# Layer 1's projection: GpSimd adds x and its normalised copy, ScalarE copies the features, and the logits' bias is added for five tiles at a time

## The chip, the cores and the metric

The kernel runs on one core of one Trainium2 chip. The metric is the device time of one execution in microseconds (us), and the time before is the median of three executions. Engines are named TensorE (PE in the trace, PEld for its weight loads), VectorE (DVE), ScalarE (ACT), GpSimd (POOL) and SyncE (SP). A name with a q behind it (DVEq, POOLq, SPq) is an engine's sequencer.

## The reference, cut to what matters

Node features `x` are 3125 x 256 float32. Four graph layers and four expert layers follow each other, and each adds its result to `x`. The change is in the first half of graph layer 1, the part that works on each node alone:

```
x  = x + _L1_gnn_ref(_layernorm(x), edge_index, W1, b1, W2, b2, wa1, ba1, wa2, ba2)

leaky = lambda v: jax.nn.leaky_relu(v, 0.2)
x0_i = leaky(x0 @ W1 + b1)              # x0 is the normalised x
x0_j = leaky(x0 @ W2 + b2)
a1 = x0_i @ wa1 + ba1[0]                # one logit per node
a2 = x0_j @ wa2 + ba2[0]                # one logit per node
att = sigmoid(a1[row] + a2[col])
out = segment_sum(att[:, None] * x0_j[col], row)
return out + x0
```

Three things of it return below: `out + x0` together with the residual means that `x` grows by its normalised copy; `x0_j`, the features, is kept for the second half; and each logit gets a bias.

## The kernel before

The 3125 nodes are 25 tiles (`T`) of 128 (`P`), taken in five turns (`G`) of five tiles (`U`). `x` and the features `y` stay in SBUF for all tiles (`keep_x` and `keep_y` in the trace). The function `project` makes the first half of a layer. Layers 0, 1 and 2 use it, each with its own `finish_steps`; layer 1's are in `project_gate`, whose weights W1 and W2 stand side by side, so that one product is 512 columns wide.

Statistics of all tiles come first (`node_stats`). Then the engines run a pipeline over the tiles, each engine with a queue in the order of the code, tied by semaphores:

- VectorE normalises tile t into `xn` (L410), and in the same step collects tile t-2: it adds the bias of the projection to the product while it moves it from PSUM to `y_turn` (L422), adds `xn` to `x` (L427), and calls the layer's `tile` function. For layer 1 that is the leaky ReLU in place (L1863), two dot products with `wa1` and `wa2`, each with an accumulator that is read out (L1867), two one-column additions of the logit bias (L1871), and a copy of the second 256 columns to `y` (L1872).
- TensorE turns tile t (L371) and then makes the product of tile t-1 (L359), four matmuls of 128x512 in float32.
- ScalarE copies the turned tile from PSUM to `xT` (L394), and does nothing else here.
- GpSimd has no work in `project`, and SyncE loads weights and the first blocks of the next half's matrix (L283).

`turns` writes the first and the last turn out (called static below) and puts the three in the middle into a hardware loop, in which tile numbers are computed in registers. `ago(g, k, n)` names the turn and the place of the tile n steps ago. `xn`, `y_turn`, `tmp` and `sums` have one slot for each of the five places k, so a slot is written again five tiles later; `SLOT` and `BACK` do the same for three PSUM buffers.

After the last tile VectorE waits for `y_made`, `added` and `tile_done`, signals `finished`, TensorE turns the row of logits (L380), VectorE copies it and SyncE stores it (L341). Then all engines meet, and the second half (`gate`) begins by loading that row.

Of the kernel before, what the change touches and what calls it, by code (L numbers as in the profile page):

```python
# [13 lines left out]
T = -(-N // P)  # L14
# [56 lines left out]
def turns(eng, body, last=G):  # L71

    body(0)
    with eng.Fori(1, last - 1) as g:
        body(g)
    body(last - 1)
# [211 lines left out]
def project(K, layer, w, M, bias, finish_steps):  # L289

    nc = K.nc
    with Phase(nc, f"proj{layer}") as ph:
# [18 lines left out]
        xn_made, turned, xT_made, y_sum, y_made, step = (ph.sem(n) for n in ("xn_made", "turned", "xT_made", "y_sum", "y_made", "step"))  # L311
        finished, row_turned, row_made, stored, tile_done = (ph.sem(n) for n in ("finished", "row_turned", "row_made", "stored", "tile_done"))
        base = {}
        power = (ph.sem("var_ready"), ph.sem("rstd_ready"), 1)
        with nc.Block() as block:

# [64 lines left out]

            @block.scalar
            def _(e):
                root_of(e, power, sq, rstd)

                def body(g):
                    for k in range(U):
                        t = g * U + k
                        s = SLOT[k]
                        e.wait_ge(turned, t + 1)  # L390
                        if not (isinstance(t, int) and t < 3):

                            e.wait_ge(y_sum, t - BACK[k] + 1)
                        e.copy(xT[:, s, :, :].rearrange("p h n -> p (h n)"), xT_ps[s][:, 0:H * P]).then_inc(xT_made, 1)  # L394
                turns(e, body)

            @block.vector
            def _(e):
                link = Chain(e, step)
                node_stats(e, link, x, st, mean, rstd, sq, diff, power, x_in, X_IN[max(layer, 1)])  # L400
                e.wait_ge(w_in, base["w"])

                def normalise(g, k):
                    t = g * U + k
                    if not (isinstance(t, int) and t < U):

                        e.wait_ge(turned, t - U + 1)
                        if added is not None:
                            e.wait_ge(added, t - U + 1)
                    e.tensor_scalar(xn[:, k, :], x[:, bass.ds(t, 1), :].rearrange("p a d -> p (a d)"), mean[:, bass.ds(t, 1)], rstd[:, bass.ds(t, 1)],  # L410
                                    ALU.subtract, ALU.mult).then_inc(xn_made, 1)

                def collect(g, k):
                    t = g * U + k
                    e.wait_ge(y_sum, t + 1)
                    o = y[:, bass.ds(t, 1), :].rearrange("p a d -> p (a d)")
                    if "tile" in F:
                        o = y_turn[:, k, :]
                    if bias is None:
                        e.tensor_copy(o, y_ps[SLOT[k]][0:P, 0:M]).then_inc(y_made, 1)  # L420
                    else:
                        e.tensor_tensor(o, y_ps[SLOT[k]][0:P, 0:M], bsb[:], ALU.add).then_inc(y_made, 1)  # L422
                    if F.get("add_xn"):

                        xt = x[:, bass.ds(t, 1), :].rearrange("p a d -> p (a d)")
                        e.wait_ge(xn_made, t + 1)
                        e.tensor_tensor(xt, xt, xn[:, k, :], ALU.add).then_inc(added, 1)  # L427
                    if "tile" in F:
                        e.wait_ge(y_made, t + 1)
                        F["tile"](e, t, k, o, y, tile_done)  # L430

                added = ph.sem("added") if F.get("add_xn") else None

                def body(g):
                    for k in range(U):
                        normalise(g, k)
                        if not (isinstance(g, int) and g * U + k < 2):
                            collect(*ago(g, k, 2))
                turns(e, body)
                collect(G - 1, U - 2)  # L440
                collect(G - 1, U - 1)
                e.wait_ge(y_made, T)
                if added is not None:
                    e.wait_ge(added, T)
                if "tile" in F:
                    e.wait_ge(tile_done, F["tile_steps"] * T)
                else:
                    F["finish"](e, link, y)
                    link.settle()
                e.sem_inc(finished, 1)  # L450
                if F.get("rows"):
                    src, cols = F["rows"]
                    e.wait_ge(row_turned, 1)
                    e.tensor_copy(F["rows_sb"][0:cols, :], row_ps[0][0:cols, 0:P]).then_inc(row_made, 1)
# [1395 lines left out]
def project_gate(K):  # L1850

    def steps(K, ph):
        tmp = ph.sb("tmp", [P, U, 2, D])
        sums = ph.sb("sums", [P, 2, U])
        leaky, dotted, passed = ph.sem("leaky"), ph.sem("dotted"), ph.sem("passed")
        wa = ph.sb("wa", [P, 2, D])
        ba = ph.sb("ba", [P, 2])
        a1 = ph.sb("a1", [P, T])
        rows = ph.sb("rows", [T, P])

        def tile(e, t, k, o, y, done):

            e.scalar_tensor_tensor(out=o, in0=o, scalar=0.2, in1=o, op0=ALU.mult, op1=ALU.max).then_inc(leaky, 1)  # L1863
            e.wait_ge(leaky, t + 1)
            e.sem_inc(passed, 1)
            for i in range(2):
                e.tensor_tensor_reduce(tmp[:, k, i, :], o[:, i * D:(i + 1) * D], wa[:, i, :], 1.0, 0.0, ALU.mult, ALU.add, sums[:, i, k:k + 1]).then_inc(dotted, 1)  # L1867

            e.wait_ge(dotted, 2 * (t + 1))
            for i, into in enumerate((a1, K.a2)):  # L1870
                e.tensor_scalar(into[:, bass.ds(t, 1)], sums[:, i, k:k + 1], ba[:, i:i + 1], None, ALU.add).then_inc(done, 1)  # L1871
            e.tensor_copy(y[:, bass.ds(t, 1), :].rearrange("p a d -> p (a d)"), o[:, D:2 * D]).then_inc(done, 1)  # L1872

        return dict(
            loads=[(wa[:, i, :], bcast(K.inp[f"L1_gnn_wa{i + 1}"], P)) for i in range(2)]
            + [(ba[:, i:i + 1], bcast(K.inp[f"L1_gnn_ba{i + 1}"], P)) for i in range(2)],
            add_xn=True, tile=tile, tile_steps=3,
            rows=(a1[:], T), rows_sb=rows,
            row_stores=[(K.row_a1.rearrange("o (t p) -> (o t) p", p=P), rows[:])],
        )  # L1880
    project(K, 1, K.inp["L1_W"], 2 * D, K.inp["L1_b"], steps)

def project_norm(K):

    def steps(K, ph):
        def tile(e, t, k, o, y, done):
            e.tensor_scalar(y[:, bass.ds(t, 1), :].rearrange("p a d -> p (a d)"), o, K.norm[:, bass.ds(t, 1)], None, ALU.mult).then_inc(done, 1)
        return dict(tile=tile, tile_steps=1)
    project(K, 2, K.inp["L2_W"], D, K.inp["L2_gnn_b"], steps)  # L1890

# [692 lines left out]
```

## Time and profile before

| | |
|---|---|
| median of 3 executions | 3928.68 us (3925.89 to 3930.49) |
| profiled execution | 3931.27 us, its span 3929.5 us |
| VectorE busy over the span | 2072.6 us (53%) |
| ScalarE busy over the span | 1085.7 us (28%) |
| GpSimd busy over the span | 925.1 us (24%) |
| TensorE busy over the span | 2935.7 us (75%) |
| first normalisation of layer 1's projection | 1823.80 us from the span's start |
| first collection (L422) | 1829.29 us |
| last copy of the features (L1872) starts | 1918.08 us |

The shares are means over stages with different limits. The stage of the change is the stretch from 1823.80 to about 1918.4 us. Whether an edit in it is worth anything is read from that stretch alone: which engine is never idle there, and what of its work is taken away.

### The profile page before, as it was taken

What the parts mean: (1) busy time and instruction counts of PE and PEld (TensorE: products, weight loads), DVE (VectorE), ACT (ScalarE), POOL (GpSimd) and SP (SyncE); (2) the same over time, 40 slices, a digit from 0 to 9 for tenths busy, and PEclk for the clock granted to TensorE, in tenths of its full rate; (3) what the DMA queues carried; (4) which work ended last, traced back from release to release, by engine and by line L of the source; (5) the groups of instructions that cost most, each with busy time, mean ns of one, the idle gap of its engine ahead of it and who ended that gap; (6) DMA issues with size and microseconds to landing.
All of it is one profiled execution on the core that took longest, in us unless ns stands there. A gap on an engine that the chain in (4) does not pass through costs nothing. (4 is left out here: it accounts for less than half of the span.)

```text
span 3929.5 us, 60766 instructions
## 1 busy us (share of the span) xinstructions
PE 2935.7 (75%) x15652; PEld 2347.6 (60%) x15653; DVE 2072.6 (53%) x4349; ACT 1085.7 (28%) x2483; POOL 925.1 (24%) x704
## 2 busy tenths in 40 slices
PE   3366656544777775995699879997985995897796
PEld 2133333323666655993355679996885884697785
DVE  5799998985565546446634431113366223545322
ACT  1023344431333211331122213332431222342221
POOL 0000000006876550331000023331000663000463
PEclk9798787766888785998999789998996997997998
DMA  2432333334444325663144466664663775275677
GB/s 77 168 98 93 129 134 134 134 117 113 110 103 96 82 69 214 183 186 97 60 148 141 153 202 179 186 177 142 205 208 119 186 188 162 73 248 176 157 188 203
DMA packets 310655, 573.29 MB, mean 146 GB/s; under 512 B 65156, under 2 KB 239944, under 8 KB 292904
## 3 DMA queue, kind: packets, MB, share of 16 engines
q1 hardware_dynamic: 220488, 475.15, 36.0%
q0 software_dynamic: 73216, 88.13, 11.8%
q10 hardware_dynamic: 16800, 8.20, 0.9%
q8 instruction: 71, 1.16, 0.1%
q14 instruction: 80, 0.66, 0.1%
HBM read 423.15 MB, written 151.00 MB: 146 GB/s over the span
## 5 line engine op out<-in xcount | busy, mean ns | idle before, releaser
L2420 ACT ACTIVATE blk_hidT<-blk_h,blk_w 128x128 f32<-128x128 f32 x1152 | 329.3, 368 | 866.8 <-PE blk_h L2378 866.8
L2378 PE MATMUL blk_h<-blk_xT,blk_w 128*128 128x128 f32 x4608 | 554.9, 277 | 0.0
L2378 PEld LDWEIGHTS blk_h<-blk_xT,blk_w 128*128 128x128 f32 x4608 | 537.9, 194 | 0.5
L2388 PE MATMUL blk_y<-ffn_w,blk_hidT 128*128 x2304 | 530.2, 379 | 0.0
L2342 POOL DMA_INDIRECT blk_xg<-xn,gidx x200 | 196.2, 981 | 1324.3 <-POOLq L68 1146.3
L806 PE MATMUL cnt_acc<-cnt_hot_cell,cnt_hot_src 125*128 x1216 | 301.5, 406 | 256.0 <-DVE cnt_hot_cell L913 254.7
L2453 DVE TENSOR_TENSOR blk_y<-blk_y,ffn_b 128x256 f32<-128x256 f32 x200 | 84.9, 424 | 722.1 <-PE blk_y L2388 718.3
L2353 POOL DMA_INDIRECT xres<-blk_y,sidx x200 | 317.1, 1585 | 582.0 <-DVE blk_y L2456 389.0
L2388 PEld LDWEIGHTS blk_y<-ffn_w,blk_hidT 128*128 128x128 f32 x2304 | 422.6, 190 | 49.9 <-issue 0.7
L1515 POOL DMA_INDIRECT att_got<-feat,att_index x272 | 388.9, 1430 | 154.9 <-issue 84.4
L806 PEld LDWEIGHTS cnt_acc<-cnt_hot_cell,cnt_hot_src 125*128 x1216 | 135.9, 112 | 414.4 <-issue 371.7
L890 DVE CUSTOM_DVE_ANT_0 cnt_junk<-cnt_a_row,cnt_gone 128x3200 bf16<-128x3200 f32 x100 | 347.6, 3483 | 17.4 <-ACT cnt_gone L831 11.1
L1554 PE MATMUL att_ag<-att_msg,att_hot 125*128 125x260 f32 x720 | 249.0, 505 | 104.7 <-DVE att_hot L1769 58.2
L1084 PE MATMUL agg_p<-agg_counts,agg_upper 128*128 128x416 f32 (+1 forms) x800 | 281.3, 352 | 20.4 <-ACT agg_counts L1187 7.4
L1104 PE MATMUL agg_p<-agg_wgt,keep_y 128*128 128x384 f32 (+1 forms) x800 | 271.9, 503 | 12.0 <-DVE agg_wgt L1320 10.9
L1084 PE MATMUL agg_p<-agg_counts,agg_lower 128*128 128x416 f32 (+1 forms) x800 | 279.0, 349 | 0.0
L1554 PEld LDWEIGHTS att_ag<-att_msg,att_hot 125*128 125x128 f32 x720 | 171.0, 249 | 152.3 <-issue 87.5
L913 DVE TENSOR_SCALAR cnt_hot_cell<-cnt_cells,cnt_offset,edges_key 125x800 f16 x608 | 254.6, 480 | 0.0
L1104 PEld LDWEIGHTS agg_p<-agg_wgt,keep_y 128*128 128x128 f32 x800 | 153.1, 192 | 130.1 <-issue 37.4
L858 ACT COPY cnt_strip<-cnt_acc 128x400 f32<-128x400 f32 x200 | 88.7, 495 | 508.9 <-PE cnt_acc L811 508.9
L1187 ACT CAST agg_counts<-layer_block 128x1664 fp32r<-128x1664 f32 (+1 forms) x100 | 150.2, 1535 | 191.9 <-PE agg_p L1084 147.3
L1320 DVE TENSOR_TENSOR agg_wgt<-agg_wgt,layer_block 128x1664 f32<-128x1664 f32 (+1 forms) x50 | 90.3, 1823 | 167.9 <-ACT agg_wgt L1184 167.9
(401 smaller groups left out, 3915.5 us busy)
## 6 DMA issues: line engine op xcount, KB each, us to landing
blk_w<-in_L_w1b SPq DMA_DIRECT2D x88, 1028.0 KB
blk_w<-in_L_w1b SPq DMA_DIRECT2D x112, 514.0 KB
layer_block<-adj SPq DMA_DIRECT2D x50, 832.0 KB, 4.6
adj<-cnt_strip SPq DMA_DIRECT2D x25, 1600.0 KB, 7.1
adjT<-cnt_counts SPq DMA_DIRECT2D x25, 1600.0 KB, 10.5
layer_block<-adj SPq DMA_DIRECT2D x50, 768.0 KB, 4.3
layer_block<-adjT SPq DMA_DIRECT2D x25, 832.0 KB, 4.7
layer_block<-adjT SPq DMA_DIRECT2D x25, 768.0 KB, 4.3
```

The lines of the kernel that those rows point to most:

```text
L806: ins = e.matmul(acc[i % 2][h][:, 0:HALF], hot_src[:, at, n, :].rearrange("p a d -> p (a d)"), hot_cell[:, at, n, h * HALF:(h + 1) * HALF] ...
L890: e.tensor_tensor_reduce(junk[:, h % 2, :], a_row[:, h, :], gone[:], 1.0, -FAR, ALU.subtract, ALU.max, top_j[:, k, h:h + 1]).then_inc(top_ ...
L913: ins = e.tensor_scalar(hot_cell[:, into, n, :].rearrange("p a d -> p (a d)"), cells[:], offset[:, bass.ds(w, 1)], K.key[:, bass.ds(t + n, ...
L1084: ins = e.matmul(ps[4 * i + c][0:M, 0:n], part_[:, s, i * M:(i + 1) * M], counts[:, s, c0:c0 + n], start=isinstance(t, int) and t == 0 and ...
L1104: ins = e.matmul(ps[4 * i + c][0:M, 0:n], feat[:, t, i * M:(i + 1) * M], rhs, start=isinstance(t, int) and t == 0, stop=isinstance(t, int) ...
L1515: e.indirect_dma_start(got[:, k, i, :], None, K.feat, bass.IndirectOffsetOnAxis(ap=index[:, k, i:i + 1], axis=0)).then_inc(gathered[k], 16)
L1554: ins = e.matmul(ag[k][:, 0:FW], hot[:, k, i, :], msg[:, k, i, :], start=i == 0, stop=False)
L2342: e.indirect_dma_start(xg[:, b % B4, :], None, K.xn, bass.IndirectOffsetOnAxis(ap=K.gidx[:, b:b + 1], axis=0)).then_inc(gathered[b % B4], 16)
L2353: e.indirect_dma_start(K.xres, bass.IndirectOffsetOnAxis(ap=K.sidx[:, b:b + 1], axis=0), y[:, b % B4, :], None, bounds_check=bound, oob_is ...
L2378: ins = e.matmul(h_ps[s][c // 4][:, (c % 4) * 128:(c % 4 + 1) * 128], w1[:, s4, h * F + c * 128:h * F + (c + 1) * 128], xT[:, s, h, :], st ...
L2388: ins = e.matmul(y_ps[s][:, 0:D], hidT[:, s, c, :], w2[:, bass.ds(x_, 1), c, :].rearrange("p a f -> p (a f)"), start=c == 0, stop=c == FC - 1)
L2420: e.activation(hidT[:, s, c, :], h_ps[s][c // 4][:, (c % 4) * 128:(c % 4 + 1) * 128], func, bias=w1[:, s4, H * F + c:H * F + c + 1]).then_ ...
```

## The change

Three pieces of VectorE's work per tile are moved or gathered in layer 1's projection.

- `x += xn` goes to GpSimd, which waits for `xn_made` of the tile.
- The copy of the features to `y` goes to ScalarE (`beside`), three tiles behind its copy of `xT`. It waits for `leaky` of its tile, and signals `put`. VectorE waits for `put` before it writes `y_turn` of the slot again; ScalarE gives `U` of these at the start, so that the first five tiles don't wait.
- The two additions of the logit bias are made once for five tiles, on 128x5, when place k = 4 has been collected. At k = 0 VectorE now waits for `done` before `sums` is written again.

```diff
@@ project, scalar @@
+                if F.get("beside"):
+                    e.sem_inc(F["put"], U)
                 root_of(e, power, sq, rstd)
...
                         e.copy(xT[:, s, :, :].rearrange("p h n -> p (h n)"), xT_ps[s][:, 0:H * P]).then_inc(xT_made, 1)
+                        if F.get("beside") and not (isinstance(t, int) and t < 3):
+                            F["beside"](e, *ago(g, k, 3), y, y_turn)
+                turns(e, body)
+                if F.get("beside"):
+                    for k in range(U - 3, U):
+                        F["beside"](e, G - 1, k, y, y_turn)
+
+            @block.gpsimd
+            def _(e):
+                if not F.get("add_xn"):
+                    return
+
+                def body(g):
+                    for k in range(U):
+                        t = g * U + k
+                        xt = x[:, bass.ds(t, 1), :].rearrange("p a d -> p (a d)")
+                        e.wait_ge(xn_made, t + 1)
+                        e.tensor_tensor(xt, xt, xn[:, k, :], ALU.add).then_inc(added, 1)
                 turns(e, body)
@@ project, vector, collect @@
                     e.wait_ge(y_sum, t + 1)
+                    if F.get("beside"):
+
+                        e.wait_ge(F["put"], t + 1)
...
-                    if F.get("add_xn"):
-
-                        xt = x[:, bass.ds(t, 1), :].rearrange("p a d -> p (a d)")
-                        e.wait_ge(xn_made, t + 1)
-                        e.tensor_tensor(xt, xt, xn[:, k, :], ALU.add).then_inc(added, 1)
                     if "tile" in F:
                         e.wait_ge(y_made, t + 1)
-                        F["tile"](e, t, k, o, y, tile_done)
+                        F["tile"](e, t, g, k, o, y, tile_done)
...
                 if "tile" in F:
-                    e.wait_ge(tile_done, F["tile_steps"] * T)
+                    e.wait_ge(tile_done, F["tile_steps"])
+                    if F.get("beside"):
+                        e.wait_ge(F["put"], T + U)
@@ project_gate, tile @@
             e.wait_ge(leaky, t + 1)
+            if k == 0 and not (isinstance(t, int) and t < U):
+                e.wait_ge(done, 2 * g)
             e.sem_inc(passed, 1)
...
-
+            if k < U - 1:
+                return
             e.wait_ge(dotted, 2 * (t + 1))
             for i, into in enumerate((a1, K.a2)):
-                e.tensor_scalar(into[:, bass.ds(t, 1)], sums[:, i, k:k + 1], ba[:, i:i + 1], None, ALU.add).then_inc(done, 1)
-            e.tensor_copy(y[:, bass.ds(t, 1), :].rearrange("p a d -> p (a d)"), o[:, D:2 * D]).then_inc(done, 1)
+                e.tensor_scalar(into[:, bass.ds(t - (U - 1), U)], sums[:, i, :], ba[:, i:i + 1], None, ALU.add).then_inc(done, 1)
+
+        def beside(e, g, k, y, y_turn):
+
+            t = g * U + k
+            e.wait_ge(leaky, t + 1)
+            e.copy(y[:, bass.ds(t, 1), :].rearrange("p a d -> p (a d)"), y_turn[:, k, D:2 * D]).then_inc(put, 1)
...
-            add_xn=True, tile=tile, tile_steps=3,
+            add_xn=True, tile=tile, tile_steps=2 * G, beside=beside, put=put,
```

Layer 2's `tile` only follows the new arguments; its work is the same.

## Rows read from the trace of the kernel before

**Rows 1.** One window: busy PE, PEld, DVE, ACT, POOL; granted clock, DMA share, GB/s.

```profile
1835.00:1905.00 70.00, 41.13 (x114) 16.29 (x114) 62.12 (x212) 7.08 (x19) 0.00 (x0) 1.00 0.00 0
```

**Rows 2.** Timeline of one tile in the last, static turn: start, duration.

```profile
1902.00 0.41 DVE L410 TENSOR_SCALAR proj_xn<-keep_x,proj_mean,proj_rstd 128x256 f32<-128x256 f32 x1
1902.32 0.68 DVE L422 TENSOR_TENSOR proj_y_turn<-proj_yp,proj_b 128x512 f32<-128x512 f32 x1
1902.46 0.44 PE L371 MATMUL proj_xTp<-ident,proj_xn 128*128 128x128 f32 x2 [1.23 <-DVE proj_xn L410]
1902.73 1.88 PE L359 MATMUL proj_yp<-proj_w,proj_xT 128*128 128x512 f32 x4
1902.92 0.41 DVE L427 TENSOR_TENSOR keep_x<-keep_x,proj_xn 128x256 f32<-128x256 f32 x1
1903.25 0.68 DVE L1863 SCALAR_TENSOR_TENSOR proj_y_turn<-proj_y_turn 128x512 f32<-128x512 f32 x1
1904.11 0.43 DVE L1867 CUSTOM_DVE_ANT_0 proj_tmp<-proj_y_turn,proj_wa 128x256 f32<-128x256 f32 x1 [0.18 <-DVE proj_y_turn L1863]
...
1904.46 0.42 DVE L1867 CUSTOM_DVE_ANT_0 proj_tmp<-proj_y_turn,proj_wa 128x256 f32<-128x256 f32 x1
...
1904.93 0.21 DVE L1871 TENSOR_SCALAR proj_a<-proj_sums,proj_ba 128x1 f32<-128x1 f32 x1
...
1905.18 0.28 DVE L1872 COPY keep_y<-proj_y_turn 128x256 f32<-128x256 f32 x1
1905.38 0.41 DVE L410 TENSOR_SCALAR proj_xn<-keep_x,proj_mean,proj_rstd 128x256 f32<-128x256 f32 x1
```

**Rows 3.** Timeline, VectorE in the loop: normalisations 15 tiles apart, and one tile's end.

```profile
1839.16 0.41 DVE L410 TENSOR_SCALAR proj_xn<-keep_x,proj_mean,proj_rstd 128x256 f32 x1
...
1845.33 0.42 DVE L1867 CUSTOM_DVE_ANT_0 proj_tmp<-proj_y_turn,proj_wa 128x256 f32<-128x256 f32 x1
...
1846.55 0.41 DVE L410 TENSOR_SCALAR proj_xn<-keep_x,proj_mean,proj_rstd 128x256 f32 x1
...
1895.22 0.41 DVE L410 TENSOR_SCALAR proj_xn<-keep_x,proj_mean,proj_rstd 128x256 f32<-128x256 f32 x1
```

**Rows 4.** Timeline, layer 2's projection: bias addition and next operation, static and looped.

```profile
2739.37 0.42 DVE L422 TENSOR_TENSOR proj_y_turn<-proj_yp,proj_b 128x256 f32<-128x256 f32 x1
2739.83 0.35 DVE L1888 TENSOR_SCALAR keep_y<-proj_y_turn,norm 128x256 f32<-128x256 f32 x1
...
2742.14 0.42 DVE L422 TENSOR_TENSOR proj_y_turn<-proj_yp,proj_b 128x256 f32<-128x256 f32 x1
2742.74 0.35 DVE L1888 TENSOR_SCALAR keep_y<-proj_y_turn,norm 128x256 f32 x1 [0.18 <-DVE proj_y_turn L422]
```

**Rows 5.** Groups of instructions, GpSimd and ScalarE: nearest relatives of the two moved operations.

```profile
L1938 POOL TENSOR_TENSOR keep_x<-keep_x,keep_y 128x1280 f32<-128x1280 f32 x5 | 14.2, 2881 | 17.0 <-POOLq L68 17.0
L1996 ACT ACTIVATE mlp_h<-mlp_h,mlp_fadd,mlp_fmul 128x500 f32<-128x500 f32 x12 | 8.4, 790 | 1.7 <-DVEq L2030 1.7
```

**Rows 6.** Timeline, layer 2's expert stage: GpSimd's start behind VectorE's result.

```profile
2422.56 0.35 DVE L2456 TENSOR_SCALAR blk_y<-blk_y,wslot 128x256 f32<-128x256 f32 x1
...
2423.77 1.59 POOL L2353 DMA_INDIRECT xres<-blk_y,sidx  x1 [4.38 <-DVE blk_y L2456]
```

**Rows 7.** Single lines of code in layer 0's attention: durations in ns, min/median/max.

```profile
L1515 POOL DMA_INDIRECT att_got<-feat,att_index x272: 1207/1214/2692, 912.9 to 1445.8; - x136
...
L1744 DVE SCALAR_TENSOR_TENSOR att_high_e<-att_high_e,att_block x25: 1757/1759/1759, 961.4 to 1357.1; 128x1536 f32<-128x1536 f32 x25
...
L1721 DVE TENSOR_SCALAR att_hotT<-att_rows,att_mine x90: 343/350/772, 914.4 to 1448.7; 128x500 f16 x90
```

**Rows 8.** Timeline, layer 0's attention: the two engines side by side.

```profile
1099.38 1.75 DVE L1741 TENSOR_TENSOR att_high_e<-att_high_e,att_low_e 128x1536 f32<-128x1536 f32 x1
1099.65 2.57 POOL L1515 DMA_INDIRECT att_got<-feat,att_index  x1 [0.30 <-issue]
1101.24 1.76 DVE L1744 SCALAR_TENSOR_TENSOR att_high_e<-att_high_e,att_block 128x1536 f32<-128x1536 f32 x1
```

More of the change, by code:

```diff
@@ L313, in project @@
         base = {}
+        added = ph.sem("added") if F.get("add_xn") else None
         power = (ph.sem("var_ready"), ph.sem("rstd_ready"), 1)
@@ L422, in collect @@
                         e.tensor_tensor(o, y_ps[SLOT[k]][0:P, 0:M], bsb[:], ALU.add).then_inc(y_made, 1)
-                    if F.get("add_xn"):
-                        xt = x[:, bass.ds(t, 1), :].rearrange("p a d -> p (a d)")
-                        e.wait_ge(xn_made, t + 1)
-                        e.tensor_tensor(xt, xt, xn[:, k, :], ALU.add).then_inc(added, 1)
                     if "tile" in F:
                         e.wait_ge(y_made, t + 1)
-                        F["tile"](e, t, k, o, y, tile_done)
-                added = ph.sem("added") if F.get("add_xn") else None
+                        F["tile"](e, t, g, k, o, y, tile_done)
                 def body(g):
@@ L1854, in steps @@
         sums = ph.sb("sums", [P, 2, U])
-        leaky, dotted, passed = ph.sem("leaky"), ph.sem("dotted"), ph.sem("passed")
+        leaky, dotted, passed, put = ph.sem("leaky"), ph.sem("dotted"), ph.sem("passed"), ph.sem("put")
         wa = ph.sb("wa", [P, 2, D])
@@ L1859, in steps, with tile @@
         rows = ph.sb("rows", [T, P])
-        def tile(e, t, k, o, y, done):
+        def tile(e, t, g, k, o, y, done):
             e.scalar_tensor_tensor(out=o, in0=o, scalar=0.2, in1=o, op0=ALU.mult, op1=ALU.max).then_inc(leaky, 1)
             e.wait_ge(leaky, t + 1)
+            if k == 0 and not (isinstance(t, int) and t < U):
+                e.wait_ge(done, 2 * g)
             e.sem_inc(passed, 1)
@@ L1886, in steps, with tile @@
     def steps(K, ph):
-        def tile(e, t, k, o, y, done):
+        def tile(e, t, g, k, o, y, done):
             e.tensor_scalar(y[:, bass.ds(t, 1), :].rearrange("p a d -> p (a d)"), o, K.norm[:, bass.ds(t, 1)], None, ALU.mult).then_inc(done, 1)
-        return dict(tile=tile, tile_steps=1)
+        return dict(tile=tile, tile_steps=T)
     project(K, 2, K.inp["L2_W"], D, K.inp["L2_gnn_b"], steps)
```

## The prediction

> **What bounds the stage now.** I read the busy time by window first, then the timeline of single tiles, and last the groups and timelines of other stages that hold relatives of the moved operations. In the window, VectorE is busy 62.1 of 70 us, TensorE 41.1, ScalarE 7.1, GpSimd nothing, at a granted clock of 1.00 and with no DMA [rows 1]. The timeline of one tile shows why VectorE sets the pace: its operations follow each other without a wait on another engine, while the turning of a tile on TensorE sat idle 1.23 us for VectorE's normalisation [rows 2]. So each 0.1 us taken off VectorE's tile is worth 25 x 0.1 us, until TensorE is next. No transfer lies in the stage, and the second half starts only when `finished` is given, so what is saved here reaches the end undiminished.
>
> A static tile takes 1905.38 - 1902.00 = 3.38 us. From start to start: normalise 0.32, bias addition 0.60, `x += xn` 0.33, leaky ReLU 0.86, dot 0.35, then from the second dot to the next normalisation 0.92, made of 0.47 to the first logit addition, 0.25 to the copy, 0.20 for the copy [rows 2]. In the loop 15 tiles take 1895.22 - 1839.16 = 56.06 us, 3.74 each; from the second dot to the next normalisation it is 1.22, because addresses are computed in registers there [rows 3].
>
> **`x += xn` leaves VectorE.** It looks like 0.33 us, but it is less. The leaky ReLU waits for the bias addition's own end, and the addition to `x` filled that time: from bias start to ReLU start there are 0.93 us now [rows 2]. Layer 2's projection shows the same wait without a filler. Static: 0.46 between starts with a 0.42 operation, 0.04 behind its end; in the loop 0.60, 0.18 behind its end [rows 4]. With this bias addition of 0.68 that makes 0.72 static and 0.86 in the loop, so the edit is worth 0.21 static and 0.07 in the loop.
>
> **The logit additions and the copy.** For k < 4 nothing is left between the second dot and the next normalisation but the dot itself, 0.35 like the first [rows 2]. Static: 0.92 - 0.35 = 0.57 saved. In the loop the normalisation still needs its addresses; the 1.22 hold 0.30 more than the static 0.92 for three kinds of computed address, and I leave 0.20 of it to the normalisation: 1.22 - 0.55 = 0.67 saved, say 0.66. For k = 4 the two additions stay (128x5 instead of 128x1, no visible price), and only the copy goes: 0.20 both ways.
>
> **The sum on VectorE.** Tiles collected in static code: 0, 1, 2 and 18 to 24, of which 19 and 24 are k = 4. In the loop: 3 to 17, of which 4, 9 and 14 are k = 4.
> - static, k < 4: 8 x (0.21 + 0.57) = 6.2
> - static, k = 4: 2 x (0.21 + 0.20) = 0.8
> - loop, k < 4: 12 x (0.07 + 0.66) = 8.8
> - loop, k = 4: 3 x (0.07 + 0.20) = 0.8
>
> Together 16.6 us. A static tile would take 3.38 - 0.78 = 2.60, a looped one about 3.0.
>
> **The new waits.** `put`, in front of the bias addition of tile t, asks for ScalarE's copy of tile t-5. ScalarE works 0.37 us per tile now (7.08 us for 19) [rows 1]. The copy it gets costs less than the 0.79 of a 500-column operation on SBUF [rows 5] and more than nothing; I take 0.6 by its width, 1.0 per tile in all against a period of 2.6. It is issued in the tile in which `leaky` of t-3 has long been given, so it never holds the next copy of `xT`, and `put` is some two tiles early. The last copy starts beside the last two dots (0.35 + 0.47 us) [rows 2] and ends about with them; if it didn't, that would be 0.2 us once. `added` of t-5 and `done` of the turn before are given a tile or more ahead. An extra wait in VectorE's queue has at least 0.3 us of running operation to hide under. All at nothing; uncovered, 25 waits at the 0.04 of [rows 4] would be 1 us.
>
> **TensorE next.** The product of tile t-1 ends 1902.73 + 1.88 - 1902.00 = 2.61 us after the normalisation of t starts [rows 2]. VectorE wants it one period and 0.32 later, at 2.92: 0.3 us are left static, 0.7 in the loop. VectorE stays the bound.
>
> **GpSimd's add beside VectorE.** The nearest row is the same operation, 128x1280 in 2.88 us [rows 5], 0.58 for a fifth; with a tenth of a microsecond of it taken as fixed, 0.66. Its lane is free for it. The question is the time at which it reads SBUF. It starts r behind the normalisation's end, at 0.41 + r, and ends at 1.07 + r; the leaky ReLU now starts 0.32 + 0.72 = 1.04 static, 1.18 in the loop. Layer 0's attention shows that these two engines hold each other up: a GpSimd DMA instruction of 1.21 us takes up to 2.69 [rows 7], and 2.57 where two VectorE operations with two SBUF inputs run beside it [rows 8]; VectorE's 0.35 us comparison in float16 takes up to 0.77 [rows 7]. But VectorE's own two-input operation stays at 1.757 to 1.759 in all 25 [rows 7]. So below the loss is nothing (GpSimd gives way). Above, the ReLU waits for the add's end. With r = 0.05, TensorE's answer to the same signal [rows 2], that is 0.08 x 10 static tiles; with r = 0.86, GpSimd's start behind VectorE in the expert stage (2423.77 - 2422.91) [rows 6], the add comes behind the ReLU, see below. I take r = 0.2, nearer to TensorE's since the 0.86 stands before an indirect DMA: 10 x 0.23 + 15 x 0.09 = 3.6, rounded to 3.4 as the loop's gaps vary.
>
> The Trainium skill (SBUF — State Buffer, Who interferes with whom) says that a VectorE instruction with two SBUF inputs contends with a GpSimd instruction that reads SBUF, and that the first to issue holds the shared port for its whole length. The leaky ReLU and both dots are of that kind, the bias addition is not. By that rule alone, with every add fully in the way, the loss would be 25 x 0.66 = 16.5 and nothing would be gained; the trace agrees for GpSimd's side, 1.21 becoming 2.57.
>
> **Result.** 16.6 - 3.4 = 13.2 us. Against the profiled execution that is 3931.27 - 13.2 = 3918.1, its span 3916.3. That execution is 2.6 above the median of the runs, so the median goes to 3928.68 - 13.2 = 3915.5. What a measurement here can tell from no change is about 0.2%, 7.9 us.
>
> **Rivals.**
> - GpSimd gives way entirely, as in the 25 equal two-input durations [rows 7]: 16.6 gained, 3912.1. Against it: those neighbours were DMA instructions, not an add that reads two tiles.
> - GpSimd answers late (r above 0.63 static and 0.77 looped, up to 0.86 [rows 6]): the add finds the ReLU running, takes the port at its end (1.72 static), and holds the first dot, due 0.18 behind the ReLU, for 0.66 - 0.18 = 0.48: 25 x 0.48 = 12.0 lost, 4.6 gained, 3924.1. Within 0.2%. For it: from the ReLU on, every VectorE operation of a tile has two SBUF inputs, so a late add has nowhere to go. Against it: the wait in [rows 6] stands before a DMA instruction.
> - The time is hidden anyway: TensorE's product is late by more than the 0.3 us that are left, for instance since turning and product share one queue. At 0.3 us lost per tile, 25 x 0.3 = 7.5, the gain is 13.2 - 7.5 = 5.7, and the time 3923.0. Against it: the slack was read at the full clock that the stage has throughout [rows 1], and nothing in the change touches TensorE's work.
> - Slower: GpSimd's add is far longer on a small tile than a fifth of the large one. If it held the port for 1.59 us, the longest plain GpSimd record here [rows 6], from 0.61 to 2.20, the ReLU would start 1.16 late static and 1.02 in the loop: 11.6 + 15.3 = 26.9 lost, 10.3 slower net, 3939. It decides from 0.98 us lost per tile (16.6 + 7.9 over 25). Against it: 0.58 by [rows 5].
>
> **Chances.** The forecast (8 to 16 gained) 0.60; gives way entirely 0.13; late add 0.13; TensorE late 0.07; slower 0.07. So faster by over 0.2% is 0.73, within it 0.20, slower 0.07. The range runs from the give-way case with 3 us for loop gaps that vanish with the removed addresses (the loop's 3.74 against the 3.69 of its steps, 0.33 + 0.60 + 0.33 + 0.86 + 0.35 + 1.22, and the executions' spread), 3909, to the two cases of small gain with the same spread, 3926. The slower case is left out.
>
> **What the next profile would show.** Static periods of 2.6 to 2.8 us and looped ones of 3.0 to 3.2 between normalisations; bias start to ReLU start 0.72 and 0.86 if the port is free, more by the loss if not; GpSimd adds of 0.6 to 0.7 us beginning 0.05 to 0.3 behind the normalisation; the dots at 0.42 us each; ScalarE copies of about 0.6 with no wait of VectorE on them; the stage some 13 us shorter, everything behind it shifted. Wrong would be: a ReLU or dot stretched or late by 0.5, a VectorE wait on TensorE in every tile, or an add over 1 us.

## The result and the profile after

The changed kernel takes 3910.08 us (median of 5, 3907.04 to 3912.87), beside 3926.3 us for the kernel before in the same sessions (median of 5, 3920.16 to 3930.49). The ratio is 0.9953, with a 95% interval of 0.9943 to 0.9964. Of 3926.3 us that is 18.5 us (14.1 to 22.4 by the interval; the two medians themselves lie 16.2 apart), where 13.2 were forecast, and 8 to 16 as the forecast's own case. The direction and the picture of the stage were right, the size was 5 us too small. The 3910.08 us lie inside the 3909 to 3926 of the forecast, but only by luck of the base: the range was worked out from 3928.68, and the kernel before took 3926.3 beside the changed one. Its lower end is 17.3 under that, and a gain of 18.5 is past it. The whole time alone could not tell a gain of 16 from one of 18.5; the stage can.

The stage itself can be measured far more finely than the whole. From the first normalisation to the store of the logits' row it took 95.59 us (1823.80 to 1919.39) and now takes 77.59 us (1828.49 to 1906.08): 18.0 us less. The two profiled spans differ by 20.6 us (3929.5 and 3908.9); the other 2.6 lie outside the stage and inside the executions' spread.

The window in the middle of the stage, in the changed kernel: length, busy time of PE, PEld, DVE, ACT and POOL, granted clock, DMA share.

```profile
1840.00:1900.00 60.00, 44.79 (x125) 17.76 (x124) 53.34 (x152) 14.51 (x43) 14.74 (x21) 1.00 0.00 0
```

VectorE was busy 89% of its window [rows 1] and is busy 89% of this one, still the engine that sets the pace; TensorE went from 59% to 75%.

The timeline of one tile in the last, static turn, the counterpart of [rows 2]:

```profile
1894.81 0.41 DVE L431 TENSOR_SCALAR proj_xn<-keep_x,proj_mean,proj_rstd 128x256 f32<-128x256 f32 x1
1895.14 0.69 DVE L446 TENSOR_TENSOR proj_y_turn<-proj_yp,proj_b 128x512 f32<-128x512 f32 x1
...
1895.28 0.44 PE L372 MATMUL proj_xTp<-ident,proj_xn 128*128 128x128 f32 x2 [0.53 <-DVE proj_xn L431]
1895.30 0.73 POOL L415 TENSOR_TENSOR keep_x<-keep_x,proj_xn 128x256 f32<-128x256 f32 x1 [1.95 <-DVE proj_xn L431]
...
1895.86 0.72 DVE L1882 SCALAR_TENSOR_TENSOR proj_y_turn<-proj_y_turn 128x512 f32<-128x512 f32 x1
...
1896.02 0.41 ACT L1899 COPY keep_y<-proj_y_turn 128x256 f32<-128x256 f32 x1
...
1896.76 0.42 DVE L1888 CUSTOM_DVE_ANT_0 proj_tmp<-proj_y_turn,proj_wa 128x256 f32<-128x256 f32 x1 [0.18 <-DVE proj_y_turn L1882]
...
1897.11 0.42 DVE L1888 CUSTOM_DVE_ANT_0 proj_tmp<-proj_y_turn,proj_wa 128x256 f32<-128x256 f32 x1
...
1897.46 0.41 DVE L431 TENSOR_SCALAR proj_xn<-keep_x,proj_mean,proj_rstd 128x256 f32<-128x256 f32 x1
```

2.65 us against 3.38. From bias start to ReLU start there are 0.72 us, from the second dot to the next normalisation 0.35, both as predicted. GpSimd starts 0.08 us behind the normalisation's end. And the same piece of the timeline in the loop, the counterpart of [rows 3]:

```profile
1880.93 0.41 DVE L431 TENSOR_SCALAR proj_xn<-keep_x,proj_mean,proj_rstd 128x256 f32 x1
1881.26 0.68 DVE L446 TENSOR_TENSOR proj_y_turn<-proj_yp,proj_b 128x512 f32<-128x512 f32 x1
...
1881.52 0.73 POOL L415 TENSOR_TENSOR keep_x<-keep_x,proj_xn 128x256 f32 x1 [2.10 <-DVE proj_xn L431]
...
1881.97 0.82 DVE L1882 SCALAR_TENSOR_TENSOR proj_y_turn<-proj_y_turn 128x512 f32<-128x512 f32 x1
...
1883.33 0.42 DVE L1888 CUSTOM_DVE_ANT_0 proj_tmp<-proj_y_turn,proj_wa 128x256 f32<-128x256 f32 x1
...
1883.68 0.41 DVE L431 TENSOR_SCALAR proj_xn<-keep_x,proj_mean,proj_rstd 128x256 f32 x1
```

2.75 us, where about 3.0 were forecast. Two numbers are smaller than predicted: the ReLU starts 0.71 behind the bias addition and not 0.86, and the normalisation starts 0.35 behind the second dot and not 0.55. In the other direction, the ReLU takes 0.82 us where 0.68 was its own length. All ReLUs and adds of the stage, min/median/max in ns:

```profile
L1882 DVE SCALAR_TENSOR_TENSOR proj_y_turn<-proj_y_turn x25: 691/820/843, 1834.7 to 1903.1; 128x512 f32<-128x512 f32 x25
...
L415 POOL TENSOR_TENSOR keep_x<-keep_x,proj_xn x25: 722/727/818, 1829.0 to 1897.9; 128x256 f32 x15, 128x256 f32<-128x256 f32 x10
```

From the 6th to the 21st tile's normalisation (15 tiles, those of the loop) it is 44.83 us against 56.06: 11.2 of the 18.0 us come from there, 6.8 from the ten static tiles and the ends.

### The profile page after: what moved, and what is told of

It reads as the page before. It is cut to its first block and busy times, and to the rows that moved or that the text cites. A ratio compares the mean times of both kernels' runs of the same rounds, so it can differ in the third digit from the quotient of the medians.

```text
span 3908.9 us, 60759 instructions
## 1 busy us (share of the span) xinstructions
PE 2928.3 (75%) x15652; PEld 2343.4 (60%) x15653; DVE 2058.9 (53%) x4259; ACT 1093.5 (28%) x2508; POOL 940.6 (24%) x729
## 5 line engine op out<-in xcount | busy, mean ns | idle before, releaser
L909 DVE CUSTOM_DVE_ANT_0 cnt_junk<-cnt_a_row,cnt_gone 128x3200 bf16<-128x3200 f32 x100 | 347.9, 3485 | 15.5 <-ACT cnt_gone L850 11.2
```

The costliest lines, as they stand in the source:

```text
L909: e.tensor_tensor_reduce(junk[:, h % 2, :], a_row[:, h, :], gone[:], 1.0, -FAR, ALU.subtract, ALU.max, top_j[:, k, h:h + 1]).then_inc(top_ ...
```

## The experiments

All are read by the stage as defined above, 95.59 us before and 77.59 with the whole change, from one profile each; the ratio of the whole time to the kernel before on the same chip stands beside it. Rows 1 to 4 of the table ran on one chip, rows 5 to 8 on a second, 9 and 10 on a third, 11 and 12 on the first again.

| kernel | stage us | ratio, 95% interval |
|---|---|---|
| add alone on GpSimd | 92.17 | 0.9983 (0.9973 to 0.9993) |
| copy alone on ScalarE | 92.34 | 0.9989 (0.9980 to 0.9999) |
| logits' bias alone, by five tiles | 84.12 | 0.9973 (0.9963 to 0.9983) |
| copy and logits' bias | 80.24 | 0.9953 (0.9940 to 0.9967) |
| changed, no add at all | 74.04 | 0.9933 (0.9915 to 0.9951) |
| changed, add made twice | 82.40 | 0.9950 (0.9931 to 0.9969) |
| changed, add held back to the dots | 86.74 | 0.9958 (0.9944 to 0.9972) |
| changed, VectorE's turns written out | 75.04 | 0.9942 (0.9924 to 0.9961) |
| changed, dots moved | 69.38 | 0.9934 (0.9921 to 0.9947) |
| changed, dots moved and turns written out | 68.99 | 0.9925 (0.9910 to 0.9940) |
| before, logits' bias one tile later | 87.91 | 0.9982 (0.9972 to 0.9991) |
| changed, dots moved and add held back | 65.71 | 0.9922 (0.9908 to 0.9935) |

The intervals of the ratio are 0.2 to 0.4% wide, 8 to 15 us; differences of a few us between two of these kernels are read from the stage alone.

**The add alone**

```diff
 the gpsimd block of the change, and without
-                        e.tensor_tensor(xt, xt, xn[:, k, :], ALU.add).then_inc(added, 1)   # collect, VectorE
```

> Only the first edit is made: GpSimd adds xn to x, the copy and the logit additions stay on VectorE, tile by tile. The stage is measured from the first normalisation to the store of the logits' row, 95.6 us before and 77.6 with the whole change. Theory (the leaky ReLU has no address to compute, so the gap that comes back behind the bias addition is the short one in the loop too, and GpSimd's add costs the ReLU 0.15 us in the loop and 0.05 outside): 0.06 saved per looped tile and 0.16 per static one, 15 x 0.06 + 10 x 0.16 = 2.5, stage 93.1. Rival (the prediction's step: 0.07 saved in the loop, so that the port costs more than is saved): 15 x -0.08 + 10 x 0.16 = 0.4, stage 95.2.

Measured 92.17: 3.4 us saved, more than both, and clearly not the 0.4 of the rival. Static periods (from one tile's normalisation to the next one's) went from 3.39 to 3.21, near the 0.16 of the theory; in the loop they went from 3.68 to 3.60 to 3.65 with the ReLU at 0.82. By the 15 looped tiles, 54.58 us against 56.06, the loop gave 1.5 us where the theory had 0.9.

**The copy alone**

```diff
 the ScalarE part of the change; logits' bias per tile as before
-            e.tensor_copy(y[:, bass.ds(t, 1), :]..., o[:, D:2 * D]).then_inc(done, 1)
```

> Only the second edit is made: ScalarE copies the features. Theory (the normalisation's addresses are computed while the instruction before it runs, and behind a short one they show): 0.19 saved per static tile, only 0.10 per looped one, 3.4 us, stage 92.2. Rival (the copy is worth its own 0.20 anywhere): 5.0 us, stage 90.6. ReLU durations: 0.68 if GpSimd's add is what lengthens them, 0.73 to 0.84 if ScalarE's copy from the same tile buffer is.

Measured 92.34, the theory's 92.2: static tiles 0.19 shorter, most looped ones 0.10. So in the loop the copy was worth half of what it took, as the theory has it: the rest had covered address work of the normalisation. The ReLU stays at 0.68 to 0.69, so ScalarE's copy doesn't hold it.

**The logits' bias alone**

```diff
+            e.tensor_copy(y[:, bass.ds(t, 1), :]..., o[:, D:2 * D]).then_inc(put, 1)
+            if k < U - 1:
+                return
             e.wait_ge(dotted, 2 * (t + 1))
```

> Only the third edit is made: the logits' bias for five tiles at a time, the copy and the addition to x stay on VectorE. Theory (edits interact through the address work): 8 x 0.37 static and 12 x 0.41 looped, 7.9 us, stage 87.7. Rival (the three edits add up to the 18.0 of the whole): 12.1 us, stage 83.5.

Measured 84.12. Here my theory fell and its rival held: 11.5 us saved, and 3.4 + 3.3 + 11.5 = 18.2 against the 18.0 of the whole, so the edits add up. Nearly two thirds of the gain come from the logits' bias, that is from taking out eight of ten one-column instructions in five tiles. The timeline of the loop shows why it is so much, first the copy in the kernel before, whose normalisation starts at 1846.55 [rows 3], then this kernel:

```profile
1846.15 0.28 DVE L1872 COPY keep_y<-proj_y_turn 128x256 f32 x1
```

```profile
1846.93 0.42 DVE L1882 CUSTOM_DVE_ANT_0 proj_tmp<-proj_y_turn,proj_wa 128x256 f32<-128x256 f32 x1
...
1847.28 0.29 DVE L1883 COPY keep_y<-proj_y_turn 128x256 f32 x1
1847.48 0.41 DVE L418 TENSOR_SCALAR proj_xn<-keep_x,proj_mean,proj_rstd 128x256 f32 x1
```

The copy and the normalisation have the same computed addresses as before and follow each other by 0.20 us, the static value, where it was 0.40. The 1.22 us of [rows 3] from second dot to normalisation became 0.55. The address work of these two is not gone; it no longer shows. This kernel alone doesn't say whether the missing wait or the missing instructions did that; the kernel with the logits' bias one tile later, below, does.

**Copy and logits' bias together**

```diff
 the whole change, but x += xn stays in VectorE's collect
```

> The second and third edit together, the addition to x stays on VectorE. Theory: the whole change without what GpSimd's add gives, 77.6 + 25 x 0.21 - 2.8 = 80.0, so the two together give 15.6, 4 more than the sum of each alone (3.4 + 7.9), because only now no short instruction stands in front of the looped normalisation. Rival (sum of each alone): 84.3. ReLU at 0.68 us throughout.

Measured 80.24, near the 80.0 of the theory. But the reason given there, a short instruction ahead of the normalisation, was refuted by the run before. The number is met all the same, because it was taken from the whole change less the add's part. The rival's 84.3 failed only by the 7.9 us that it took for the logits' bias: with the two gains as measured, 3.3 and 11.5, the plain sum gives 80.9. The add on GpSimd is worth 80.24 - 77.59 = 2.65 us here, and 3.4 alone.

**No add at all**

```diff
-            def _(e): ... e.tensor_tensor(xt, xt, xn[:, k, :], ALU.add).then_inc(added, 1)   # GpSimd
-            add_xn=True, tile=tile, ...
+            tile=tile, ...
```

> The changed kernel with the addition of xn to x left out altogether (the layer's residual lacks its normalised part). Theory (GpSimd's read of SBUF holds up VectorE's two-input ReLU): ReLU back to 0.68 us, 2.8 us saved against the changed kernel, stage 74.8. Rival (ScalarE's copy or the denser pipeline lengthens the ReLU): ReLU stays at 0.73 static and 0.82 looped, stage 77.6.

Measured 74.04: with GpSimd's add the stage is 3.55 us longer than without it (2.8 by the theory), and ScalarE's copy, which is still there, holds nothing. All ReLUs and all normalisations of this kernel, min/median/max in ns:

```profile
L1869 DVE SCALAR_TENSOR_TENSOR proj_y_turn<-proj_y_turn x25: 691/692/693, 1832.4 to 1897.4; 128x512 f32<-128x512 f32 x25
...
L418 DVE TENSOR_SCALAR proj_xn<-keep_x,proj_mean,proj_rstd x50: 404/409/414, 1826.2 to 2747.4; 128x256 f32 x30, 128x256 f32<-128x256 f32 x20
```

The changed kernel's normalisations:

```profile
L431 DVE TENSOR_SCALAR proj_xn<-keep_x,proj_mean,proj_rstd x50: 406/410/817, 1828.5 to 2753.2; 128x256 f32 x30, 128x256 f32<-128x256 f32 x20
```

The ReLU is back at 0.69 in all 25. The one normalisation of 0.817 us in the changed kernel is gone too. In the loop 15 tiles take 41.65 us, so of the 3.55 us 44.83 - 41.65 = 3.2 lie there and 0.4 outside. The held ReLUs explain 15 x 0.13 = 2.0 of the 3.2. About 0.9 more lie at the two places where VectorE's loop branches back: the period there is 3.35 and 3.09 us in the changed kernel and 2.63 and 2.61 without the add. What GpSimd has to do with that no run here shows. The kernel before, with nothing on GpSimd, takes 4.05 and 4.02 there against 3.68 elsewhere, and the changed kernel with VectorE's turns written out takes 2.74 at both, like its other tiles.

**The add made twice**

```diff
+                        e.tensor_tensor(F["spare"][:, k, :], xt, xn[:, k, :], ALU.add).then_inc(F["spared"], 1)
                         e.tensor_tensor(xt, xt, xn[:, k, :], ALU.add).then_inc(added, 1)
```

> The changed kernel with GpSimd's add made twice per tile, first into a spare tile, then into x. Theory (one port, held for a whole instruction): GpSimd reads for about 0.7 us more, so the ReLU or a dot is held that long: 0.5 to 0.7 per tile, 13 to 18 us more than the changed kernel, stage 90 to 95, the whole gain gone. Rival (VectorE goes first and GpSimd gives way): below 3 us more, stage below 81.

Measured 82.40: 4.8 us more, between the two. The size in the theory was wrong, and the rival's picture, that GpSimd gives way, held only for the start of the second add. The timeline in the loop shows the two engines taking turns:

```profile
1850.65 0.82 DVE L1884 SCALAR_TENSOR_TENSOR proj_y_turn<-proj_y_turn 128x512 f32<-128x512 f32 x1
...
1850.88 1.18 POOL L416 TENSOR_TENSOR keep_x<-keep_x,proj_xn 128x256 f32 x1
1851.66 0.68 DVE L1890 CUSTOM_DVE_ANT_0 proj_tmp<-proj_y_turn,proj_wa 128x256 f32<-128x256 f32 x1 [0.18 <-DVE proj_y_turn L1884]
```

The second add is issued while the ReLU runs and takes 1.18 us instead of 0.73: it is held until the ReLU is nearly through. Then it holds the first dot, 0.68 instead of 0.42. At most 0.26 us per tile reach VectorE, because the rest of its hold lies beside the end of the ReLU and in the gap of 0.18 between ReLU and dot, which VectorE spends waiting for its own result.

**The add held back to the dots**

```diff
                         e.wait_ge(xn_made, t + 1)
+                        if not (isinstance(t, int) and t < 2):
+                            e.wait_ge(F["leaky"], t - 1)
```

> The changed kernel with GpSimd's add held back until the ReLU of the tile collected in the same step has ended, so that it meets the dots. This is the prediction's rival of the late add. Theory (who issues first holds the port): outside the loop GpSimd starts 0.08 us behind the ReLU, ahead of the first dot at 0.18, and the dot is held for about 0.5 us, 10 x 0.5 = 5 us; in the loop GpSimd is ready at 0.20, behind the dot, waits for the dots and reaches the normalisation: between nothing and 0.5 us, stage 83 to 90. Rival (dots don't share the port): stage 74.8, as without the add.

Measured 86.74, 12.7 us above the kernel without the add, and inside the theory's range. This is the prediction's rival of the late add, priced there at 12.0. Two pieces of its timeline, first static, then in the loop:

```profile
1840.03 0.72 POOL L417 TENSOR_TENSOR keep_x<-keep_x,proj_xn 128x256 f32<-128x256 f32 x1 [2.43 <-DVE proj_y_turn L1884]
...
1840.07 0.96 DVE L1890 CUSTOM_DVE_ANT_0 proj_tmp<-proj_y_turn,proj_wa 128x256 f32<-128x256 f32 x1 [0.19 <-DVE proj_y_turn L1884]
...
1886.88 0.43 DVE L1890 CUSTOM_DVE_ANT_0 proj_tmp<-proj_y_turn,proj_wa 128x256 f32<-128x256 f32 x1 [0.18 <-DVE proj_y_turn L1884]
1886.93 0.95 POOL L417 TENSOR_TENSOR keep_x<-keep_x,proj_xn 128x256 f32 x1 [2.53 <-DVE proj_y_turn L1884]
1887.23 0.08 DVE L1890 DVE_READ_ACCUMULATOR2_ANT proj_sums<- 128x1 f32 x1
1887.23 0.94 DVE L1890 CUSTOM_DVE_ANT_0 proj_tmp<-proj_y_turn,proj_wa 128x256 f32<-128x256 f32 x1
```

Static, the add starts first, 0.04 ahead, and the first dot takes 0.96. In the loop, in most tiles, the first dot starts first, here by 0.05, and keeps its 0.43; the add waits for it (0.95) and then holds the second dot, 0.94, not the normalisation as the theory had it. Who starts first decides which one is held, not whether one is. The Trainium skill (SBUF — State Buffer, Who interferes with whom) states that issue order decides who blocks, and that the first to issue gets the shared ports for its whole instruction. The trace agrees on the order; on the length it shows a little less, as follows.

The static case gives the length of a hold: the dot ends at 1841.03, its own 0.42 before that is 1840.61, and that is 0.58 behind the add's start. The same 0.58 fits the changed kernel: 1881.52 + 0.58 + 0.69 = 1882.79, and its ReLU ended at 1882.79. So VectorE goes on about 0.15 us before the add's record ends. The whole time of this kernel fell by more (16.5 us, at least 11.0 by its interval) than its stage did (8.9); nothing here explains that remainder.

**VectorE's turns written out**

```diff
-                turns(e, body)
+                for g in range(G):
+                    body(g)          # VectorE, this layer
```

> The changed kernel with VectorE's five turns written out in this layer (the other engines keep their loops). Theory (what is left of the loop's cost is address and branch work): 15 tiles at the static 2.65 and 3.04 in place of 2.99 each, 15 x 0.26 = 3.9 us less and the ReLU's longer hold (0.15 for 0.05) gone only where GpSimd starts early, stage 73.5 to 74.5. Rival (the written-out code has to be fetched and costs more than the loop): stage 78 or more.

Measured 75.04, 2.6 us less and not the 3.9, so half a microsecond outside the theory's range: k < 4 tiles keep their 2.75, since GpSimd stays in its loop and starts 0.18 to 0.20 behind the normalisation, and only the k = 4 tiles (3.52 to 3.13 and 3.27) and the turns' ends (3.35 and 3.09 to 2.74) get shorter. The written-out code cost nothing in the stage, against the rival.

**The dots moved**

```diff
 order of one step on VectorE
-  normalise(t); bias(t-2); ReLU(t-2); dots(t-2)
+  normalise(t); bias(t-2); dots(t-3); ReLU(t-2)
```

> The changed kernel with the two dots of a tile moved between the bias addition and the ReLU of the next tile. Theory (two waits of VectorE on its own previous result are exposed in every tile, 0.72 - 0.60 behind the bias addition and 0.18 behind the ReLU, and the ReLU moves out of GpSimd's way): 0.12 + 0.18 = 0.3 per tile, 7.5 us, and up to 2.4 us of held ReLU, if GpSimd's add isn't met by the dots instead; stage 68 to 71. Rival (TensorE becomes the bound: its product ends 2.61 us behind the normalisation of its step and the new period would be 2.35): stage 71 to 73 with VectorE waiting for TensorE in most tiles.

> The changed kernel with both: dots moved and VectorE's turns written out. Theory: the static period of 2.35 is below what TensorE allows (transposes and product in one queue, about 2.3 plus 0.3 of waiting), so most of the second saving is lost to a wait for TensorE: stage 66 to 69. Rival (TensorE keeps up): stage 65 or less.

Measured 69.38 and 68.99, both in the theory's range, but the second for another reason than it gave. Periods are 2.47 in the loop and 2.38 outside in both kernels; TensorE still waits for VectorE's normalisation in them, so it is not the bound. What is left is the add, which now meets the first dot:

```profile
1850.25 0.73 POOL L415 TENSOR_TENSOR keep_x<-keep_x,proj_xn 128x256 f32 x1 [1.74 <-DVE proj_xn L431]
...
1850.59 0.67 DVE L1897 CUSTOM_DVE_ANT_0 proj_tmp<-proj_y_turn,proj_wa 128x256 f32<-128x256 f32 x1
```

**The logits' bias one tile later, in the kernel before**

```diff
-            e.wait_ge(dotted, 2 * (t + 1))
-            (two additions for tile t)
+            if not (isinstance(t, int) and t < 1):
+                e.wait_ge(dotted, 2 * t)
+                (two additions for tile t - 1)
```

> The kernel before with one thing moved: the two logit additions of a tile are made one tile later, so that they no longer wait for the dot just ahead of them. No instruction is removed, no address either. Theory (the wait for a result just issued stops VectorE's queue, and the address work of the three instructions behind it then shows; with nothing to wait for, it is done while the dots run): 0.12 saved per static tile, 0.12 + 0.10 + 0.19 = 0.41 per looped one, 10 x 0.12 + 15 x 0.41 = 7.4, stage 88.2 against 95.6. Rival (the prediction's picture, address work costs its time in front of each looped instruction whatever stands ahead): 25 x 0.12 = 3.0, stage 92.6.

Measured 87.91, by the theory: 7.7 us for moving a wait, with every instruction and every computed address still there. The loop's period fell from 3.68 to 3.26, which is also the static one. The timeline in the loop:

```profile
1849.35 0.42 DVE L1867 CUSTOM_DVE_ANT_0 proj_tmp<-proj_y_turn,proj_wa 128x256 f32<-128x256 f32 x1
1849.69 0.08 DVE L1867 DVE_READ_ACCUMULATOR2_ANT proj_sums<- 128x1 f32 x1
1849.69 0.21 DVE L1872 TENSOR_SCALAR proj_a<-proj_sums,proj_ba 128x1 f32 x1
1849.82 0.20 DVE L1872 TENSOR_SCALAR a<-proj_sums,proj_ba 128x1 f32 x1
1849.94 0.28 DVE L1878 COPY keep_y<-proj_y_turn 128x256 f32 x1
1850.14 0.41 DVE L410 TENSOR_SCALAR proj_xn<-keep_x,proj_mean,proj_rstd 128x256 f32 x1
```

Second dot to normalisation: 0.79 us, against 1.22 in [rows 3]. This is the missing step of the prediction, shown by itself.

```profile
L1871 DVEq FUSED_REGOPS  x1: 53/53/53, 1845.8 to 1845.8; - x1
L1872 DVEq ALU_OP  x1: 40/40/40, 1846.0 to 1846.0; - x1
L410 DVEq FUSED_REGOPS  x1: 99/99/99, 1846.3 to 1846.3; - x1
```

With the additions one tile later, around a second dot from 1849.35 to 1849.77, the rows of both additions, of the copy and of the normalisation are:

```profile
L1872 DVEq ALU_OP  x2: 40/42/45, 1849.3 to 1849.4; - x2
L1878 DVEq ALU_OP  x1: 40/40/40, 1849.5 to 1849.5; - x1
L410 DVEq FUSED_REGOPS  x1: 99/99/99, 1849.7 to 1849.7; - x1
```

Before, all of it starts behind the dot; now all of it starts before the dot is through.

**The dots moved and the add held back**

```diff
 the moved dots, and on GpSimd
                         e.wait_ge(xn_made, t + 1)
+                        if not (isinstance(t, int) and t < 2):
+                            e.wait_ge(F["leaky"], t - 1)
```

> The kernel with the moved dots (69.4 us), and GpSimd's add also waits for the ReLU of its step, so that it starts 0.1 to 0.3 us into the next normalisation. Theory (one port; a hold of 0.58 us from the start of the add, which can only wait behind the normalisation and then lies beside the bias addition, which doesn't use the port): the first dot is back to 0.42 us, 15 x 0.25 + 7 x 0.16 = 4.9 us to be had, of which TensorE lets through what keeps the period at 2.29 or above (product 2.61 us behind the normalisation, minus 0.32): 2.47 to 2.30, stage 66 to 67. Rival (the normalisation is held instead, as the third one of the changed kernel was with 0.82 us): stage 71 or more, normalisations of 0.5 us and above.

Measured 65.71, 0.3 under the theory's range, and every normalisation behind the third took 0.40 to 0.41, against the rival. The timeline in the loop:

```profile
1849.56 0.69 DVE L448 TENSOR_TENSOR proj_y_turn<-proj_yp,proj_b 128x512 f32<-128x512 f32 x1 [0.15 <-PE proj_yp L360]
...
1851.46 0.41 DVE L433 TENSOR_SCALAR proj_xn<-keep_x,proj_mean,proj_rstd 128x256 f32 x1
1851.78 0.74 POOL L417 TENSOR_TENSOR keep_x<-keep_x,proj_xn 128x256 f32 x1 [1.78 <-DVE proj_y_turn L1891]
1851.78 0.68 DVE L448 TENSOR_TENSOR proj_y_turn<-proj_yp,proj_b 128x512 f32<-128x512 f32 x1
...
1852.38 0.42 DVE L1899 CUSTOM_DVE_ANT_0 proj_tmp<-proj_y_turn,proj_wa 128x256 f32<-128x256 f32 x1
```

The add lies beside the bias addition, and the dots are at 0.42 again. Most periods are 2.22 to 2.46. Some bias additions now wait for TensorE's product, by 0.04 or, as above, 0.15 us. In the window 1835 to 1880 VectorE is busy 43.95 of 45 us and TensorE 40.75; both are near their end. This kernel beats the changed one: its ratio interval ends at 0.9935, that of the change begins at 0.9943. Its median was 3894.84 us beside 3927.61 for the kernel before.

## Why the prediction was right or wrong

**What bounds the stage: right.** VectorE set the pace before and after, 18.0 us saved in the stage arrived as 18.5 in the whole time, and nothing behind the stage took any of it back. Two things said on the way hold only later in the stage. In the kernel before DMA had a share of 0.77 in the window 1823 to 1835, so a transfer does lie in the stage. And the granted clock was 0.50 from 1823 to 1827, the lower level of 1.2 GHz, after TensorE had been idle for 27.7 us, and 1.00 from 1830 on. VectorE waits for TensorE's first product in that time, and the first collection starts 5.5 us behind the first normalisation in both kernels, so nothing of the sum hung on it.

**The static sum: right.** 7.0 us were summed on VectorE without GpSimd's price. The kernel without the add shows (95.59 - 56.06) - (74.04 - 41.65) = 7.1. The step that `x += xn` is worth 0.21 and not its own 0.33, because it had covered a wait, holds: 0.93 became 0.72.

**The looped sum: wrong, and the whole error.** 9.6 us were summed; 56.06 - 41.65 = 14.4 were there. The step that failed is the price of the address work. Two terms of the sum were mis-sized by it: one put address work in front of an instruction that has none, the other in front of one whose addresses are done in time:
- "in the loop 0.60, 0.18 behind its end", carried over to this bias addition as 0.86. It is 0.71 to 0.72. The row of layer 2 [rows 4] has an operation with two computed addresses behind the wait; the leaky ReLU has none. The 0.18 was taken for the price of the wait and belongs, for the most part, to addresses: the sequencer's row of that operation lies between the end of the bias addition, 2742.56, and the operation's start, 2742.74. 15 x 0.14 = 2.1 us.

```profile
L1888 DVEq FUSED_REGOPS  x1: 88/88/88, 2742.6 to 2742.6; - x1
```

- "I leave 0.20 of it to the normalisation". It is nothing. The additions to the logits waited for the dot just issued, and all address work behind that wait is recorded only after the dot; then came three short instructions and the normalisation, too close together to hide it. With the wait gone the addresses are computed while the dots run. Moving the wait alone took 0.42 us off a looped tile. 12 x 0.20 = 2.4 us.

Together 4.5 of the 4.8 us. That they nearly close the sum is in part chance. The five-tile additions still wait for their dot, and their three looped periods fell by 0.34 to 0.37 us, where the forecast's 0.27 and the 0.14 would make 0.41; and the two periods in which VectorE's loop branches back fell by 1.4 us each, against 0.9 to 1.3 for the others.

**GpSimd's price: right in sum, wrong in place.** 3.4 us forecast, 3.55 measured. But 2.3 of the 3.4 were put on static tiles, and 0.4 were there; 1.1 on the loop, and 3.2 were there. Behind the normalisation GpSimd starts after 0.08 us in static code and 0.20 in its loop (0.2 had been taken for both), the hold is 0.58 and not 0.66, and the ReLU starts equally early in both. By these numbers the ReLU is held 0.04 us static and 0.13 in the loop, which makes 0.3 and 2.0 us; the rest of the 3.2 lies mostly where the loop branches back, and its cause is open. That 3.4 met 3.55 is luck. The rivals' direction was settled too: GpSimd doesn't simply give way, and a late add costs 12.7 us, close to the 12.0 of the rival. The slower rival took 1.59 us as GpSimd's longest plain record, though [rows 5] has one of 2.88; the add's own was 0.73.

**The new waits, ScalarE, TensorE: right that they cost nothing.** ScalarE's copy takes 0.41 us where 0.6 was taken, and no wait of VectorE on it or on TensorE (but for the first product) shows. TensorE's reserve of 0.3 us was enough here; at a mean period of about 2.3, in the last kernel above, VectorE begins to wait for it.

**My theory after the result** said that the edits help each other through a short instruction ahead of the normalisation. Measured each alone they sum to 18.2, and the whole is 18.0, so they don't. The copy's 0.10 in the loop and the logits' 0.67 per looped tile (3.02 against 3.69) are explained by the wait instead.

## What to carry to other kernels

In a looped queue, look for a wait on the result of the instruction just issued. Here it cost 0.12 us of its own and uncovered 0.3 us of address work behind it, 0.42 us per tile together, and moving the dependent work one tile later took that away without removing anything. GpSimd's add was free here only beside VectorE's bias addition, which reads one operand from SBUF and the other from PSUM: ask at which time the add will run, not whether its lane is empty. A gap seen in front of one instruction belongs to that instruction and its operands; carried over to one without computed addresses it was 0.14 us per tile too large.

## What the runs showed of the hardware

- GpSimd's add of 128x256 float32 holds VectorE's instructions with two inputs in SBUF, the ReLU and the dots, until 0.58 us behind its start, though its record lasts 0.73; and it is itself held by them, its record then 0.95 and 1.18 us. The bias addition, with one operand in PSUM, ran at 0.68 to 0.69 beside every add.
- VectorE's normalisation, one tensor from SBUF and two per-partition scalars, was held too: 0.817 us where it met the first add, 0.82 at the same place in every other kernel here with the add on GpSimd, and at most 0.414 in the kernel without the add. The Trainium skill (SBUF — State Buffer, Who interferes with whom) says that a VectorE instruction with at most one SBUF input outside the two-port modes does not contend; whether this one ran in such a mode no run here shows, its 0.41 us being that of an addition of two tensors of the same size, and VectorE's copy of that size taking 0.28. Nor does a run show whether its two scalars, which also lie in SBUF, count as inputs. The measurement decides: beside GpSimd it is to be counted as one that can be held.
- When VectorE waits for its own last result, the ReLU starts 0.03 to 0.04 us behind the end of the bias addition, and the first dot about 0.18 us behind the end of the ReLU, in the loop and outside alike. Between that wait and the dot the queue also holds a semaphore increment (EVENT_SEMAPHORE, 0.02 us); which of the two instructions takes the rest no run here separates.
- The register work for computed addresses stands in the trace as rows of VectorE's sequencer, 0.04 to 0.1 us each. Behind a wait for the dot just issued it began only after the dot's end (1845.8 for 1845.75), and without that wait before it (1849.3 to 1849.7 for 1849.77).
